# Attention stages of a two-layer decoder: projections seven slots ahead, ScalarE's cast and copies in slots of their own, shift transposes in the other PSUM bank

## The chip, the cores and the metric

The kernel runs on one core of one Trainium2 chip. The metric is the device time of one execution in microseconds. Its engines are TensorE (PE; PEld is its weight load), VectorE (DVE), ScalarE (ACT), GpSimd (POOL) and SyncE (SP), which issues the DMAs here. Each works through its own queue in order; semaphores tie them together.

## The reference

A decoder of two layers over 4 batches of 256 tokens with 128 features, and a context of 256 tokens with 64 features per batch. After each of six sublayers stands `x = layernorm(x + sublayer(x))`:

- layer 0: windowed attention (16 heads of 8, window 16, the first token global), causal self-attention plus cross-attention to the context, an expert-choice mixture of 16 experts
- layer 1: a gated linear recurrence with an MLP, cross-attention to the context, a top-2 mixture of 8 experts

The attention sublayers are what the change touches:

```python
scores = einsum("bqhd,bkhd->bhqk", q * scale, k)   # windowed, causal or full
attn = softmax(scores)
x = layernorm(x + einsum("bhqk,bhkd->bqhd", attn, v).reshape(...) @ w_o + b_o)
```

## The kernel before

One function, `attention_pipeline`, builds both attention stages from a list of jobs. A job is one attention of one batch: stage one has 12 (four windowed, LOCAL; then for each batch a CAUSAL and a FULL one whose results are added), stage two has four (FULL). Every engine runs the same loop over numbered *slots*; job n starts at slot 16n, and each step of a job has an offset from it. In a slot an engine does the steps that fall there, in the order written, and semaphores make it wait. So the offsets are a schedule written by hand, which sets the order of each queue, but no times.

The steps of one job, with the lines of the profile:

- QK (L752, L753), eight slots before the start (`PRE`): the projections of q and k into bank M0. One slot later, QKE: ScalarE reads them out (L896, L897) and casts them to bf16 (L902) in the same slot.
- GpSimd splits the rest into further bf16 terms (L661 to L672, `S_PARTS`), and SP copies the six terms into the stack of the job (L628, three groups, `S_STACK`).
- V (slot 4, L772): the values into bank M1; VectorE adds the bias one slot later (VE, L981).
- From slot 16: one unit of row maxima per slot, on TensorE (L832) and VectorE (L1052). In slot 32 VectorE turns the maxima into two bf16 terms (nml, L1041 and L1043).
- SHIFT (slot 34): TensorE transposes nml into M1 (L761); a slot later ScalarE copies it (L908) and SP sends it into the stack by two DMAs (L616), behind the stack copies of later jobs in its queue.
- From slot 38: one head per slot: scores (L836), the exponential on ScalarE (L940), masks on GpSimd (L702) or VectorE (L990), and the product with the values (L877) from slot 43. Before the first head TensorE runs three fillers (L498, matmuls without use) and waits for the shift's DMAs.
- EV (slot 57): ScalarE copies the sums out of their bank (L932). OTT (59): TensorE transposes them into M0 (L791), one slot later VectorE divides (L1000, L1002) and, in the second job of a pair, adds (L1007). YT (61): transposes of y (L799), after two fillers; ScalarE copies yT (L917). OUT (63): output projection into M1 (L740); VectorE adds the residual and takes statistics (L1016, L1022, L1024) in slot 64, GpSimd the root (L721, L723) in 65, VectorE norms in 66 (L1032). X1T (67): the normed rows are transposed into M0 (L781), and ScalarE copies them in 68 (L924). The second stage's projections, or the router's logits two slots after X1T (L1744), read them.

Modulo 16, steps of different jobs fall into one slot: EV of one job and QKE with its cast of another into slot 9, the statistics of one and nml of another into slot 0, the shift into 2, X1T into 3, V into 4.

M0 and M1 are PSUM banks 6 and 7. Their uses are sorted by slot, and each use waits for the read-out of the one before. Three banks (two in stage two) take maxima, two (three) take scores. A side object adds steps: in stage one `ClassToken` (the global token, and the loads of stage one), in stage two `Router`.

Of the kernel before, what the change touches and what calls it, by code (L numbers as in the profile page):

```python
# [13 lines left out]
BF16 = mybir.dt.bfloat16  # L14
# [7 lines left out]
HEADS, HD = 16, 8  # L22
WIN = 16
P = 128
# [420 lines left out]
S_OUT, S_QK, S_QKE, S_SPLIT = 63, 0, 1, 3  # L445
S_SHIFT, S_V, S_VE = 34, 4, 5
S_MAX, S_HEAD = 16, 38
S_X1T = 67
S_EV = 57
S_OTT, S_YT = 59, 61  # L450
# [6 lines left out]
PRE = 8  # L457
# [5 lines left out]
F_FIRST = 12  # L463
# [3 lines left out]
S_LOGITS = (S_X1T + 2, 16 + S_X1T + 2, 32 + S_X1T + 2)  # L467
S_WEIGHTS = 16 + S_X1T + 5
S_COMB = 99
# [44 lines left out]
def attention_pipeline(nc, m, jobs, tag, max_banks, side=None, cleared=False, fill=16, dve_first=False):  # L514
# [6 lines left out]
    ctx = ExitStack()  # L521
    side = side(ctx) if side else None
    NJ = len(jobs)

    start = [16 * n for n in range(NJ)]
# [8 lines left out]
    begin = [start[n] - lead(n) for n in range(NJ)]  # L534
    slots = start[-1] + S_X1T + 3
# [5 lines left out]
    outs = [n for n in range(NJ) if jobs[n].out]  # L541
    out_no = {n: i for i, n in enumerate(outs)}
# [3 lines left out]
    def kept_by(engine, n, heads=HEADS):  # L546
# [7 lines left out]
    m0 = sorted([(begin[n] + S_QK, "qk", n) for n in range(NJ)] + [(start[n] + S_OTT, "ott", n) for n in range(NJ)]  # L554
                + [(start[n] + S_YT, "yt", n) for n in outs] + [(start[n] + S_X1T, "x1t", n) for n in x1ts])
    m1 = sorted([(start[n] + S_OUT, "a_out", n) for n in outs] + [(start[n] + S_SHIFT, "shift", n) for n in range(NJ)]
                + [(start[n] + S_V, "v", n) for n in range(NJ)] + (side.uses if side else []))
    for uses in (m0, m1):
        assert len({slot for slot, _, _ in uses}) == len(uses), "two uses of a shared bank in one slot"
    m0_no = {(s, n): i for i, (_, s, n) in enumerate(m0)}  # L560
    m1_no = {(s, n): i for i, (_, s, n) in enumerate(m1)}

    with ctx:
# [34 lines left out]
        def at(slot, offset):  # L598

            return start.index(slot - offset) if slot - offset in start else None  # L600

# [45 lines left out]
        def _(pool):  # L647
# [57 lines left out]
            for slot in range(slots):  # L705
# [11 lines left out]
                n = at(slot, S_OUT + 2)  # L717
# [10 lines left out]
        def _(pe):  # L728
            t = nc.tensor
            for slot in range(slots):  # L730
                if side:
                    side.tensor(pe, slot)
                n = at(slot, S_OUT)
# [21 lines left out]
                if n is not None:  # L755
                    u = m1_no["shift", n]
                    if u:
                        pe.wait_ge(m1_read, u)
                    pe.wait_ge(nm_split, 2 * n + 2)
                    for q in range(QT):  # L760
                        ins = t.transpose(M1[0:2 * HEADS, q * 64:(q + 1) * 64].bitcast(BF16), m.nml[n % 2][:, q, :],  # L761
                                          m.identb[:, :])
                    ins.then_inc(m1_full, 1)
# [10 lines left out]
                n = at(slot, S_X1T)  # L774
# [8 lines left out]
                n = at(slot, S_OTT)  # L783
# [9 lines left out]
                n = at(slot, S_YT)  # L793
# [91 lines left out]
        def _(act):  # L885
            s = nc.scalar
            for slot in range(slots):
# [3 lines left out]
                if n is not None:  # L891
                    j = jobs[n]
                    act.wait_ge(m0_full, m0_no["qk", n] + 1)
                    if n >= 2:
# [3 lines left out]
                                 bias=j.cols[1]).then_inc(m0_read, 1)  # L898
                    act.wait_ge(m0_read, m0_no["qk", n] + 1)
# [4 lines left out]
                if n is not None:  # L904
                    act.wait_ge(m1_full, m1_no["shift", n] + 1)
                    if n >= 2:
                        act.wait_ge(shift[(n - 2) % 4], 32 * ((n - 2) // 4 + 1))
                    s.copy(m.nmT[n % 2][:, :], M1[0:2 * HEADS, 0:P].bitcast(BF16)).then_inc(m1_read, 1)  # L908
                    act.wait_ge(m1_read, m1_no["shift", n] + 1)
                    s.sem_inc(nmT_in, 1)  # L910
                n = at(slot, S_YT + 1)
# [8 lines left out]
                n = at(slot, S_X1T + 1)  # L920
# [22 lines left out]
        def _(dve):  # L943
# [22 lines left out]
            for slot in range(slots):  # L966
# [24 lines left out]
                n = at(slot, S_OTT + 1)  # L991
# [17 lines left out]
                n = at(slot, S_OUT + 1)  # L1009
# [16 lines left out]
                n = at(slot, S_OUT + 3)  # L1026
# [30 lines left out]
def layer0_attention(nc, m, dram):  # L1057
# [17 lines left out]
    attention_pipeline(nc, m, jobs, "l0_", max_banks=3, side=lambda ctx: ClassToken(nc, m, dram, ctx), fill=F_FIRST)  # L1075
# [1017 lines left out]
```

## Time and profile before

| | us |
|---|---|
| timed runs (3) | 613.61, 627.54, 632.29; median 627.54 |
| profiled execution, its own time | 621.31 |
| its span, first to last instruction | 619.6 |
| first attention stage in it | about 0 to 273 |
| second attention stage in it | about 425 to 545 |
| mean granted TensorE clock | 0.911 of full speed |

Times in rows are microseconds from the start of the span. A row of the page or of a view names line, engine and operation, and what it writes and reads. "Idle before" is time in which the engine had nothing running, with the instruction that ended it.

### The profile page before, as it was taken

The numbers are of one execution on the slowest core, as the hardware profiler recorded it, in microseconds if no ns is written. First come the engines' busy times: TensorE is split into PE (matmuls) and PEld (weight loads), VectorE is DVE, ScalarE is ACT, GpSimd is POOL, SyncE is SP. The second block draws the span as 40 slices with busy tenths as digits, with TensorE's granted clock in tenths as the row PEclk, the third lists the DMA queues.
The fourth block names the chain that finished last, engine by engine and source line by source line (L and its number), as shares of the span: only waits on it lengthen the run. The fifth ranks groups of instructions, "written<-read, shape, count | busy, mean of one in ns | idle before, by whom it ended". The sixth has DMA issues, their size and how long they took to land. (4 is left out here: it accounts for less than half of the span.)

```text
span 619.6 us, 10513 instructions
## 1 busy us (share of the span) xinstructions
PE 508.2 (82%) x3848; PEld 241.4 (39%) x3848; DVE 382.4 (62%) x876; ACT 221.8 (36%) x447; POOL 182.3 (29%) x296
## 2 busy tenths in 40 slices
PE   3899988879889898852499957785989889799994
PEld 2435443333333333321149843363333333344441
DVE  7656757675675768147965678644578842255574
ACT  2214453444656556711012114222036645222221
POOL 7636365662473622125000024101533000000000
PEclk9999998997999999877689988895998986679998
DMA  7321021344411100025040021000311000514200
GB/s 229 87 61 52 4 60 46 87 124 135 139 54 52 36 19 3 3 62 246 2 137 1 3 69 84 0 2 18 93 44 54 3 3 0 159 47 143 63 17 17
DMA packets 26899, 38.03 MB, mean 61 GB/s; under 512 B 3648, under 2 KB 19520, under 8 KB 26464
## 3 DMA queue, kind: packets, MB, share of 16 engines
q1 hardware_dynamic: 26848, 37.36, 20.2%
q8 instruction: 31, 0.51, 0.3%
q14 instruction: 20, 0.16, 0.1%
HBM read 23.91 MB, written 0.59 MB: 40 GB/s over the span
## 5 line engine op out<-in xcount | busy, mean ns | idle before, releaser
L1052 DVE TENSOR_REDUCE nmax<-bank 128x2 f32<-128x512 f32 (+2 forms) x240 | 145.8, 626 | 82.2 <-PE bank L832 38.4
L940 ACT ACTIVATE arena<-bank 128x512 f32<-128x512 f32 (+2 forms) x256 | 130.1, 524 | 139.6 <-PE bank L836 100.0
L498 PE MATMUL bank<-causal_qk,identb 128*128 128x512 bf16 x309 | 98.7, 424 | 28.9 <-DVE moe_top L1330 16.0
L836 PE MATMUL bank<-arena 64*128 64x256 bf16 (+2 forms) x512 | 88.4, 266 | 1.5 <-ACT arena L940 1.5
L832 PE MATMUL bank<-arena 62*128 62x256 bf16 (+2 forms) x512 | 86.2, 260 | 3.8 <-DVE nmax L1052 3.1
L877 PE MATMUL bank<-arena 128*32 128x256 f32 (+4 forms) x1088 | 76.7, 362 | 7.3 <-ACT arena L940 4.4
L832 PEld LDWEIGHTS bank<-arena 62*128 62x128 bf16 x512 | 30.2, 95 | 68.6 <-issue 49.1
L498 PEld LDWEIGHTS bank<-causal_qk,identb 128*128 128x128 bf16 x309 | 28.2, 107 | 67.9 <-issue 41.5
L702 POOL TENSOR_SCALAR_AFFINE_SELECT arena<-arena 128x256 f32<-128x256 f32 x64 | 25.7, 409 | 58.7 <-ACT arena L940 58.0
L836 PEld LDWEIGHTS bank<-arena 64*128 64x128 bf16 x512 | 30.8, 95 | 20.3 <-issue 10.1
L877 PEld LDWEIGHTS bank<-arena 128*32 128x32 f32 x1088 | 21.7, 111 | 34.6 <-issue 21.1
L661 POOL TENSOR_TENSOR arena<-qk,arena 128x512 bf16<-128x512 f32 x15 | 17.5, 1164 | 53.1 <-ACT arena L902 53.1
L1976 DVE TENSOR_TENSOR arena<-bank,arena 128x512 f32<-128x512 f32 x24 | 16.6, 691 | 24.8 <-ACT arena L1946 24.6
L1946 ACT ACTIVATE arena<-bank 128x512 f32<-128x512 f32 x24 | 14.3, 597 | 44.5 <-PE bank L1908 44.5
L721 POOL TENSOR_SCALAR veps<-mv 128x2 f32<-128x2 f32 x12 | 2.7, 221 | 86.4 <-DVE mv L1024 86.4
L1907 PE MATMUL bank<-xT,fcw 128*128 128x512 f32 x48 | 26.4, 634 | 0.0
L1908 PE MATMUL bank<-xT,fcw 128*128 128x512 f32 x48 | 25.7, 617 | 0.0
L1914 PE MATMUL bank<-arena,fcw 128*128 128x512 f32 x48 | 24.5, 594 | 0.4 <-DVE arena L1982 0.4
L1200 POOL TENSOR_TENSOR rstd<-veps,eps 128x4 f32<-128x4 f32 x2 | 2.1, 1026 | 74.2 <-DVE veps L1440 74.2
L1893 POOL TENSOR_TENSOR rstd<-veps,eps 128x4 f32<-128x4 f32 x2 | 2.0, 1008 | 72.7 <-DVE veps L1993 72.7
L752 PE MATMUL bank<-xT,h 128*128 128x256 f32 x32 | 12.5, 475 | 11.2 <-DVE h L398 9.9
L1491 POOL TENSOR_TENSOR rstd<-veps,eps 128x4 f32<-128x4 f32 x6 | 7.1, 1182 | 43.2 <-DVE veps L1678 29.0
(284 smaller groups left out, 822.2 us busy)
## 6 DMA issues: line engine op xcount, KB each, us to landing
arena<-arena SPq DMA_DIRECT2D x96, 128.0 KB, 2.4
fcw<-in_fc1T SPq DMA_DIRECT2D x16, 256.0 KB, 3.4
arena<-in_fc2T SPq DMA_DIRECT2D x1, 4096.0 KB, 14.4
arena<-comb_rows SPq DMA_DIRECT2D x16, 256.0 KB, 5.3
fcw<-in_last SPq DMA_DIRECT2D x1, 2304.0 KB, 8.6
arena<-pos_rows SPq DMA_DIRECT2D x16, 128.0 KB, 2.9
arena<-comb_rows SPq DMA_DIRECT2D x16, 128.0 KB, 5.1
w<-in_w SPq DMA_DIRECT2D x1, 1216.0 KB, 6.2
```

Source lines behind the costliest of these rows:

```text
L498: nc.tensor.matmul(bank[:, :], m.identb[:, :], m.causal_qk[:, 0:4, :], start=True, stop=True)
L661: g.tensor_tensor(parts[:, 4], src, parts[:, 0], ALU.subtract).then_inc(split, 1)
L702: g.affine_select(out=part, in_=part, compare_op=ALU.is_ge, fill=0.0, base=0, pattern=[[0, 2], [1, P]], channel_multiplier=-1).then_inc(ke ...
L832: mins = t.matmul(mout[:, i, :], stack_rows(m, nm, h0 + i, 0, MAX_ROWS)[:, qt * P:(qt + 1) * P], stack_rows(m, nm, h0 + i, 1, MAX_ROWS)[:, ...
L836: sins = t.matmul(sout[i], stack_rows(m, nh, h, 1, SCORE_ROWS)[:, i * P:(i + 1) * P], stack_rows(m, nh, h, 0, SCORE_ROWS)[:, spans[i][0]:s ...
L877: ins = t.matmul(PV[n % len(PV)][32 * i:32 * i + 32, lo + a:lo + b], m.vaug[n % 4][:, k, h, :], m.prob[h % 8][:, o0 + a - q0:o0 + b - q0], ...
L940: s.activation(m.prob[h % 8][:, 0:w], score_bank(n, h)[:, 0:w], ACT.Exp).then_inc(exps, 1)
L1052: v.tensor_reduce(m.nmax[n % 2][:, qt, h0:h0 + nh], MX[c % NMX][:, 0:nh * (k1 - k0)].rearrange("p (h k) -> p h k", h=nh), AX.X, ALU.max, n ...
L1907: t.matmul(B[k][:, :], w1[:, f * P:(f + 1) * P], x5T[:, 512 * c:512 * c + 512], start=True, stop=True)
L1908: t.matmul(B[k + 1][:, :], w3[:, f * P:(f + 1) * P], x5T[:, 512 * c:512 * c + 512], start=True, stop=True).then_inc(hg_mm, 1)
L1914: t.matmul(ACC[c][:, :], w2[:, f, :], hid[u % 2], start=(f == 0), stop=(f == HT - 1)).then_inc(o_mm, 1)
L1976: v.tensor_tensor(sil[u % 2], B[k + 1][:, :], sil[u % 2], ALU.mult).then_inc(gs_in, 1)
```

## The change

All in `attention_pipeline` and its constants:

- QK comes seven slots before the start instead of eight (`PRE`), so in slot 9 modulo 16. QKE stays one slot behind, in 10, and the cast gets a slot of its own behind that, in 11 (`S_HIGH`). EV stays in 9. The offsets of the splitting and of the stack copies from QK are the same, so all of them come one slot later.
- V moves from offset 4 to 7, its read-out from 5 to 8.
- The shift's transposes and their copy use M0 instead of M1; their slots stay.
- The steps at the end of a job are now a tuple per job. `FAR`: OTT 60, YT 62, OUT 65, norm 69, X1T 71 (before: 59, 61, 63, 66, 67). `NEAR` has the old offsets and is used for the first job of stage one (`tight`), whose X1T the fifth job reads right after it.
- The router's steps are counted from the new X1T; its transposition (`S_COMB`) moves from 99 to 101.

```diff
@@ -8,6 +8,7 @@
 import concourse.bass as bass
 from concourse import mybir
+from collections import namedtuple
 from contextlib import ExitStack
 F32 = mybir.dt.float32
@@ -442,19 +443,20 @@
-S_OUT, S_QK, S_QKE, S_SPLIT = 63, 0, 1, 3
-S_SHIFT, S_V, S_VE = 34, 4, 5
+S_QK, S_QKE, S_HIGH, S_SPLIT = 0, 1, 2, 3
+S_SHIFT, S_V, S_VE = 34, 7, 8
 S_MAX, S_HEAD = 16, 38
-S_X1T = 67
 S_EV = 57
-S_OTT, S_YT = 59, 61
+Chain = namedtuple("Chain", "ott yt out norm x1t")
+OTT, YT, OUT, NORM, X1T = range(5)
+NEAR, FAR = Chain(59, 61, 63, 66, 67), Chain(60, 62, 65, 69, 71)
 S_FIRST = 4
 F_STACK, F_FILL, F_SHIFT, F_OTT, F_YT = 3, 2, 3, 1, 2
-PRE = 8
+PRE = 7
 S_STACK = [(3, (0,)), (5, (4, 1, 3)), (8, (2, 5))]
 F_EXPERT = 1
 F_LAST, F_NORM, F_GATED = 8, 12, 8
@@ -464,9 +466,9 @@
 S_CLS = (1, 5, 38, 42, 46)
 FC_PARTS = 16
 S_PICK = 50
-S_LOGITS = (S_X1T + 2, 16 + S_X1T + 2, 32 + S_X1T + 2)
-S_WEIGHTS = 16 + S_X1T + 5
-S_COMB = 99
+S_LOGITS = tuple(16 * n + FAR.x1t + 2 for n in range(3))
+S_WEIGHTS = 16 + FAR.x1t + 5
+S_COMB = 101
 S_LOADS = list(range(96, 96 + 2 * (FC_PARTS + 3), 2))
 F_ROUTE = 18
 WARM = 8
@@ -511,7 +513,7 @@
                 v.memset(heads[:, k, :, u, :], 1.0).then_inc(sem, 1)
-def attention_pipeline(nc, m, jobs, tag, max_banks, side=None, cleared=False, fill=16, dve_first=False):
+def attention_pipeline(nc, m, jobs, tag, max_banks, side=None, cleared=False, fill=16, dve_first=False, tight=False):
@@ -532,13 +534,14 @@
         return -S_FIRST if jobs[n].out_of is not None and jobs[n - 1].out_of is None else PRE
     begin = [start[n] - lead(n) for n in range(NJ)]
-    slots = start[-1] + S_X1T + 3
+    slots = start[-1] + FAR.x1t + 3
     B = m.bank
     NMX, NST = max_banks, 5 - max_banks
     MX, ST, PV, M0, M1 = B[0:NMX], B[NMX:5], B[5:6], B[6], B[7]
     unit_base = [sum(len(j.units) for j in jobs[:n]) for n in range(NJ + 1)]
     outs = [n for n in range(NJ) if jobs[n].out]
+    steps = [NEAR if tight and n == 0 else FAR for n in range(NJ)]
     out_no = {n: i for i, n in enumerate(outs)}
     masked = {FULL: [], CAUSAL: [(h, "pool") for h in range(HEADS)],
               LOCAL: [(h, ("pe", "pool", "pe", "dve")[h % 4]) for h in range(HEADS)]}
@@ -551,10 +554,10 @@
     x1ts = [n for n in outs if jobs[n].out["xT"] is not None]
-    m0 = sorted([(begin[n] + S_QK, "qk", n) for n in range(NJ)] + [(start[n] + S_OTT, "ott", n) for n in range(NJ)]
-                + [(start[n] + S_YT, "yt", n) for n in outs] + [(start[n] + S_X1T, "x1t", n) for n in x1ts])
-    m1 = sorted([(start[n] + S_OUT, "a_out", n) for n in outs] + [(start[n] + S_SHIFT, "shift", n) for n in range(NJ)]
-                + [(start[n] + S_V, "v", n) for n in range(NJ)] + (side.uses if side else []))
+    m0 = sorted([(begin[n] + S_QK, "qk", n) for n in range(NJ)] + [(start[n] + steps[n].ott, "ott", n) for n in range(NJ)]
+                + [(start[n] + steps[n].yt, "yt", n) for n in outs]
+                + [(start[n] + S_SHIFT, "shift", n) for n in range(NJ)] + [(start[n] + steps[n].x1t, "x1t", n) for n in x1ts])
+    m1 = sorted([(start[n] + steps[n].out, "a_out", n) for n in outs] + [(start[n] + S_V, "v", n) for n in range(NJ)] + (side.uses if side else []))
     for uses in (m0, m1):
         assert len({slot for slot, _, _ in uses}) == len(uses), "two uses of a shared bank in one slot"
     m0_no = {(s, n): i for i, (_, s, n) in enumerate(m0)}
@@ -598,6 +601,11 @@
         def at(slot, offset):
             return start.index(slot - offset) if slot - offset in start else None
+
+        def late(slot, step, more=0):
+
+            found = [n for n in range(NJ) if start[n] + steps[n][step] + more == slot]
+            return found[0] if found else None
         def early(slot, offset):
@@ -714,7 +722,7 @@
                     n = early(slot, offset)
                     if n is not None:
                         splitting(n, step)
-                n = at(slot, S_OUT + 2)
+                n = late(slot, OUT, 2)
                 if n is not None and jobs[n].out:
                     i = out_no[n]
                     pool.wait_ge(var_ready, i + 1)
@@ -730,7 +738,7 @@
             for slot in range(slots):
                 if side:
                     side.tensor(pe, slot)
-                n = at(slot, S_OUT)
+                n = late(slot, OUT)
                 if n is not None and jobs[n].out:
                     u = m1_no["a_out", n]
                     if u:
@@ -753,14 +761,12 @@
                     t.matmul(M0[:, SEQ:2 * SEQ], j.w[1], j.kvT[0:j.rows, sl], start=True, stop=True).then_inc(m0_full, 1)
                 n = at(slot, S_SHIFT)
                 if n is not None:
-                    u = m1_no["shift", n]
-                    if u:
-                        pe.wait_ge(m1_read, u)
+                    pe.wait_ge(m0_read, m0_no["shift", n])
                     pe.wait_ge(nm_split, 2 * n + 2)
                     for q in range(QT):
-                        ins = t.transpose(M1[0:2 * HEADS, q * 64:(q + 1) * 64].bitcast(BF16), m.nml[n % 2][:, q, :],
+                        ins = t.transpose(M0[0:2 * HEADS, q * 64:(q + 1) * 64].bitcast(BF16), m.nml[n % 2][:, q, :],
                                           m.identb[:, :])
-                    ins.then_inc(m1_full, 1)
+                    ins.then_inc(m0_full, 1)
                 n = at(slot, S_V)
                 if n is not None:
                     j = jobs[n]
@@ -771,7 +777,7 @@
                         lo = j.b * SEQ + k * P
                         ins = t.matmul(M1[:, k * D:(k + 1) * D], j.kvT[0:j.rows, lo:lo + P], j.w[2], start=True, stop=True)
                     ins.then_inc(m1_full, 1)
-                n = at(slot, S_X1T)
+                n = late(slot, X1T)
                 if n is not None and n in x1ts:
                     pe.wait_ge(m0_read, m0_no["x1t", n])
                     if n == NJ - 1:
@@ -780,7 +786,7 @@
                     for q in range(QT):
                         ins = t.transpose(M0[:, q * P:(q + 1) * P], jobs[n].out["y"][:, QT * jobs[n].b + q, :], m.ident[:, :])
                     ins.then_inc(m0_full, 1)
-                n = at(slot, S_OTT)
+                n = late(slot, OTT)
                 if n is not None:
                     pe.wait_ge(m0_read, m0_no["ott", n])
                     keep_warm(nc, m, M0, F_OTT)
@@ -790,7 +796,7 @@
                             c = 2 * q + g
                             ins = t.transpose(M0[:, c * P:(c + 1) * P], m.ot[:, g, q * P:(q + 1) * P], m.ident[:, :])
                     ins.then_inc(m0_full, 1)
-                n = at(slot, S_YT)
+                n = late(slot, YT)
                 if n is not None and jobs[n].out:
                     pe.wait_ge(m0_read, m0_no["yt", n])
                     keep_warm(nc, m, M0, F_YT)
@@ -896,19 +902,21 @@
                     s.activation(m.qk32[n % 2][:, 0:SEQ], M0[:, 0:SEQ], ACT.Identity, bias=j.cols[0], scale=SCALE)
                     s.activation(m.qk32[n % 2][:, SEQ:2 * SEQ], M0[:, SEQ:2 * SEQ], ACT.Identity,
                                  bias=j.cols[1]).then_inc(m0_read, 1)
+                n = early(slot, S_HIGH)
+                if n is not None:
                     act.wait_ge(m0_read, m0_no["qk", n] + 1)
                     if n >= 2:
                         act.wait_ge(stack[(n - 2) % 4], 16 * TERMS * ((n - 2) // 4 + 1))
                     s.copy(m.qkl[n % 2][:, 0], m.qk32[n % 2][:, :].rearrange("p (c t) -> p c t", c=2)).then_inc(high_in, 1)
                 n = at(slot, S_SHIFT + 1)
                 if n is not None:
-                    act.wait_ge(m1_full, m1_no["shift", n] + 1)
+                    act.wait_ge(m0_full, m0_no["shift", n] + 1)
                     if n >= 2:
                         act.wait_ge(shift[(n - 2) % 4], 32 * ((n - 2) // 4 + 1))
-                    s.copy(m.nmT[n % 2][:, :], M1[0:2 * HEADS, 0:P].bitcast(BF16)).then_inc(m1_read, 1)
-                    act.wait_ge(m1_read, m1_no["shift", n] + 1)
+                    s.copy(m.nmT[n % 2][:, :], M0[0:2 * HEADS, 0:P].bitcast(BF16)).then_inc(m0_read, 1)
+                    act.wait_ge(m0_read, m0_no["shift", n] + 1)
                     s.sem_inc(nmT_in, 1)
-                n = at(slot, S_YT + 1)
+                n = late(slot, YT, 1)
                 if n is not None and jobs[n].out:
                     act.wait_ge(m0_full, m0_no["yt", n] + 1)
                     if out_no[n]:
@@ -917,7 +925,7 @@
                     s.copy(m.yT[:, :], M0[:, 0:SEQ]).then_inc(m0_read, 1)
                     act.wait_ge(m0_read, m0_no["yt", n] + 1)
                     s.sem_inc(yT_in, 1)
-                n = at(slot, S_X1T + 1)
+                n = late(slot, X1T, 1)
                 if n is not None and n in x1ts:
                     act.wait_ge(m0_full, m0_no["x1t", n] + 1)
                     b = jobs[n].b
@@ -988,7 +996,7 @@
                     dve.wait_ge(exps, 16 * n + h + 1)
                     part = m.prob[h % 8][:, 0:QT * LW].rearrange("p (k c) -> p k c", k=QT)
                     v.tensor_tensor(part, part, m.local_keep[:, :, :], ALU.min).then_inc(kept_dve, 1)
-                n = at(slot, S_OTT + 1)
+                n = late(slot, OTT, 1)
                 if n is not None:
                     j = jobs[n]
                     dve.wait_ge(m0_full, m0_no["ott", n] + 1)
@@ -1006,7 +1014,7 @@
                     if j.adds:
                         link(v.tensor_tensor(m.y[n % 2][:, :, :], m.y[n % 2][:, :, :], m.y[(n - 1) % 2][:, :, :], ALU.add))
                     v.sem_inc(y_ready, 1)
-                n = at(slot, S_OUT + 1)
+                n = late(slot, OUT, 1)
                 if n is not None and jobs[n].out:
                     j = jobs[n]
                     o, i = j.out, out_no[n]
@@ -1023,7 +1031,7 @@
                     for q in range(QT):
                         ins = v.bn_aggr(m.mv[:, q, :], m.stats[:, q, :])
                     ins.then_inc(var_ready, 1)
-                n = at(slot, S_OUT + 3)
+                n = late(slot, NORM)
                 if n is not None and jobs[n].out:
                     j = jobs[n]
                     dve.wait_ge(rstd_ready, out_no[n] + 1)
@@ -1072,7 +1080,7 @@
                 out=dict(w=w128(m, "self_o"), bias="self_o", x=m.x[1], y=m.x[2], xT=None, cls=False, wait=b + 1))
         j.out_of = b + 1
         jobs.append(j)
-    attention_pipeline(nc, m, jobs, "l0_", max_banks=3, side=lambda ctx: ClassToken(nc, m, dram, ctx), fill=F_FIRST)
+    attention_pipeline(nc, m, jobs, "l0_", max_banks=3, side=lambda ctx: ClassToken(nc, m, dram, ctx), fill=F_FIRST, tight=True)
 def layer1_cross(nc, m, router):
```

## Rows read from the trace of the kernel before

**Rows 1.** The page, busy time of each engine, share of the span, instructions.
```profile
PE 508.2 (82%) x3848; PEld 241.4 (39%) x3848; DVE 382.4 (62%) x876; ACT 221.8 (36%) x447; POOL 182.3 (29%) x296
```
**Rows 2.** Two cycles of stage one: length, then busy time (instructions), clock, DMA.
```profile
core 0: us, PE busy (x) PEld busy (x) DVE busy (x) ACT busy (x) POOL busy (x), PEclk, DMA share, GB/s
186.70:203.60 16.90, 15.44 (x155) 6.13 (x153) 10.24 (x23) 11.28 (x22) 5.15 (x6) 1.00 0.18 48
203.60:222.90 19.30, 16.29 (x169) 7.24 (x166) 14.84 (x34) 9.84 (x22) 13.08 (x25) 1.00 0.16 42
```
**Rows 3.** TensorE's waits, 35 to 273 us: us in total, times, longest.
```profile
PE bank L791 <- ACT ot L932: 5.3, 8, 0.7
PE bank L740 <- ACTq L919: 4.6, 6, 0.8
PE bank L781 <- DVE x L1032: 4.6, 4, 1.5
```
**Rows 4.** TensorE's waits, 425 to 545 us.
```profile
PE bank L740 <- ACTq L919: 3.5, 4, 1.1
PE bank L832 <- DVE nmax L1052: 2.2, 9, 0.5
PE bank L781 <- DVE x L1032: 2.2, 3, 0.9
```
**Rows 5.** X1T: TensorE's wait at 48.4 to 83.9 us; a later one, by time.
```profile
PE bank L781 <- DVE x L1032: 0.7, 1, 0.7
...
100.93 0.41 PE L781 MATMUL bank<-ident,x 128*128 128x128 f32 x2 [1.51 <-DVE x L1032]
```
**Rows 6.** TensorE's waits in the drain of stage one, 264 to 273 us.
```profile
PE bank L740 <- ACTq L919: 0.6, 1, 0.6
PE bank L791 <- ACT ot L932: 0.4, 1, 0.4
```
**Rows 7.** Instructions by time, cast to OUT: start, us, engine, line, [idle before].
```profile
206.99 0.62 ACT L902 CAST arena<-qk 128x512 bf16<-128x512 f32 x1
...
207.52 0.58 ACT L932 COPY ot<-bank 128x512 f32<-128x512 f32 x1
...
208.15 0.66 PE L791 MATMUL bank<-ident,ot 128*128 128x128 f32 x4 [0.74 <-ACT ot L932]
...
210.70 0.60 PE L498 MATMUL bank<-causal_qk,identb 128*128 128x512 bf16 x2 [0.32 <-DVE y L1002]
...
213.19 0.68 PE L740 MATMUL bank<-w,yT 128*128 128x128 f32 x4 [0.84 <-ACTq L919]
```
**Rows 8.** One shift by time; last, the weight loads' waits of the whole span.
```profile
198.72 0.28 PE L761 MATMUL bank<-identb,nml 128*32 128x128 bf16 x2
...
200.31 1.14 SPq L616 DMA_DIRECT2D arena<-nmT  x2
...
200.49 0.71 PE L772 MATMUL bank<-w,xT 128*128 128x128 f32 x4
...
203.10 0.09 PEld L832 LDWEIGHTS bank<-arena 62*128 62x128 bf16 x1 [0.42 <-DMA arena<-nmT]
...
PEld bank L832 <- DMA arena<-nmT: 2.5, 5, 0.7
```
**Rows 9.** SP's issues by time: start, us from the first to the last.
```profile
212.73 4.45 SPq L628 DMA_DIRECT2D arena<-arena  x5
219.12 1.14 SPq L616 DMA_DIRECT2D arena<-nmT  x2
```
**Rows 10.** TensorE in chosen stretches: length, busy (instructions), granted clock, DMA.
```profile
98.80:102.80 4.00, 2.49 (x28) 1.00 0.15 41
102.80:106.20 3.40, 3.40 (x29) 0.50 0.00 0
...
143.70:150.60 6.90, 6.90 (x44) 0.51 0.46 153
...
505.50:522.60 17.10, 16.61 (x88) 0.50 0.01 2
```
**Rows 11.** The fillers ahead of the first maximum, by time.
```profile
20.67 2.75 PE L498 MATMUL bank<-causal_qk,identb 128*128 128x512 bf16 x12
```

## The prediction

> **What bounds the kernel now.** I read the page's busy line first [rows 1]: TensorE is busy for 82% of the span and VectorE, next, for 62%. Then two job cycles of the first attention stage [rows 2] (a cycle is the 16 slots in which one job's heads run): TensorE is busy for 15.4 of 16.9 us and for 16.3 of 19.3, while VectorE reaches 14.8 and ScalarE 11.3 at most. So a cycle ends by TensorE's own queue, and what can be won is the time in which that queue stands at a wait. The waits of TensorE in the first stage [rows 3] and in the last [rows 4] name them: L791, the transposes of the attention output (slot OTT), on ScalarE's copy of it; L740, the output projection (OUT), on ScalarE's copy of yT; L781, the transposes of the normed rows (X1T), on VectorE's norm. Together they are 5.3 + 4.6 + 4.6 + 3.5 + 2.2 = 20.2 us. Each comes once per job, with 0.4 to 1.5 us.
>
> The profiled execution took 621.31 us, its span 619.6; the three timed runs lie at 613.61, 627.54 and 632.29, so it is 1% under their median and within their spread. I sum against 621.3. A change of under 2% (12.4 us) can hardly be told from none with such a spread.
>
> **The waits that go.** For every job but the first, OTT comes one slot later with EV (the copy it waits for) where it was; YT keeps its distance to OTT; OUT has three slots after YT where it had two; the norm has four slots after OUT where it had three; X1T has two after the norm where it had one. Not won are the first job's X1T, 0.7 us [rows 5], since that job keeps the old steps, and the drains, where the slots between hold nothing: 0.6 us of L740 and 0.4 us of L791 in the first stage's [rows 6], and the same two numbers in the last stage's, the 0.4 not counted above. Left to win: OTT 5.3 - 0.4 = 4.9, OUT 4.6 + 3.5 - 1.2 = 6.9, X1T 4.6 + 2.2 - 0.7 = 6.1; together **17.9 us**.
>
> How OTT's wait comes about is seen in one cycle [rows 7]: in a single slot ScalarE runs the read-out of the projections, the cast (from 206.99, 0.62) and EV (from 207.52, 0.58), and L791 stands 0.74 us until EV ends at 208.10. With EV alone in slot 9, the read-out in 10 and the cast in 11, EV ends before the read-out starts.
>
> **What of it is given back.** First, YT: where two attentions are added, VectorE needs reciprocal, two products and the sum after OTT, and YT's filler then already waits 0.32 us for it [rows 7]. OTT to YT stays two slots, so an earlier OTT (0.7 us) only finds the same chain there: in the three such jobs outside the drain 3 x 0.7 = 2.1 us come back (0 to 2.1).
>
> Second, the shift. Its transposes (L761), ScalarE's copy (L908), two DMA issues (L616) and their landing have to end before the first score of the next job. That chain runs from 198.72 to 203.10, 4.4 us, in one job [rows 8], and TensorE, after all its work and the three fillers, still waits 0.42 us for it. V (L772, from 200.49, 4 instructions of 0.27 us started 0.1 to 0.2 apart, some 0.48 us) lay beside this chain and now comes in slot 7, behind it. Where the chain ends last, V is no longer hidden. Its price is 0.48 us in a job without slack and nothing in one with it. The trace shows five jobs whose weight loads wait for that DMA, 2.5 us together [rows 8], so 5 x 0.48 = 2.4 us, and some 0.6 us for two jobs whose slack X1T's own move takes away: **3.0 us** (0 to 7.2, if all 15 jobs pay). The Trainium skill speaks against this move: by DMA: Bandwidth & Descriptors, Rules for kernel authors, a transfer is issued early, computing goes on, and its semaphore is waited for late, as its fixed cost then lies under work. The change takes work out from between issue and wait; by that rule it is the first rival, at its upper end.
>
> Third, the queue of SP. The last two of six stack copies of the job after next (L628) stand before the shift's pair (L616) in SP's order; in [rows 9] five L628 issues end at 217.18 and L616 starts at 219.12, 1.94 us of margin. They follow GpSimd's splitting, which follows the cast, and the cast now comes two slots later: 2.1 to 2.4 us by cycles of 16.9 and 19.3 us over 16 slots [rows 2]. Put in order with the durations (EV 0.58, read-out 0.9, an exponential after each, all before the cast now), the cast starts only 1.1 us later than 206.99, as its own slot was the crowded one; the shift's copy comes earlier by OTT's and OUT's waits, 0.74 and 0.84 [rows 7]. That is 2.7 us against 1.94 in the worst kind of job, and less where no OUT lies between. Ten jobs have such copies ahead and no slack; 0 to 0.8 us each, I take 0.3: **3.0 us** (0 to 8).
>
> Small things: V of the third job now meets the class token's slot 38 in the other bank and waits for a VectorE copy: 0.5 us, once (0 to 0.7). In the prologue the first cast came before the class token's activations and comes after them now; the twelve fillers ahead of the first maximum, 2.75 us [rows 11], cover the delay of what follows from it. I put nothing; without that cover it costs at most those 2.75 us, once. Shift in bank M0 waits for yT's copy, three slots before: nothing. VectorE's slot 0 loses the residual add and the statistics, which move to slot 2, so that the shift's nml comes sooner; of the 2.2 us that TensorE waits for maxima in the last stage [rows 4] I take 1.0 as gained (0 to 2.2).
>
> **The clock.** In these stages the granted clock falls to its half (1.2 GHz) five times, 34 us in all. Three of these stretches stand in [rows 10]; the other two are like the first, with 3.5 and 3.0 us busy. Ahead of the one at 102.8 TensorE was busy for only 2.49 us of 4, and the longest X1T wait, 1.51 us until 100.93, lies in these 4 us [rows 5]; the falls at 143.7 and 505.5 come in the same way behind an X1T wait. Work done at half speed takes twice as long: the busy 3.40, 6.90 and 16.61 us would be half as much, so the three falls cost up to 13.5 us, and all five up to 16.7. If the X1T waits go, some falls may go. What else thins these stretches stays, and another place may take their role, so I take half of the three: **6.7 us** (0 to 16.7).
>
> Sum: gained 17.9 + 1.0 + 6.7 = 25.6; given back 2.1 + 3.0 + 3.0 + 0.5 = 8.6; net 17.0. 621.3 - 17.0 = **604 us**, 2.7% less.
>
> **The rivals.**
> - *The shift transfer takes over, and the clock falls stay.* V's 0.48 us is paid by all 15 jobs (7.2 us), and the X1T transposes (seven of 0.41 us, 2.9) [rows 5] likewise, as nothing else lies beside the transfer: 621.3 - 17.9 - 1.0 + 2.1 + 0.5 + 7.2 + 2.9 = 615 us. For it speaks the 0.42 us wait in [rows 8], a case with V still there; against it, that ten jobs show no such wait. [...] Chance 0.30.
> - *SP's queue holds the shift back (slower).* The mechanism is the third one above. If the stack copies reach SP late by the full two slots (2.4) while the shift comes earlier by every wait removed before it (0.74 + 0.84 + 1.5), then 5.5 - 1.9 = 3.6 us are waited in each of ten jobs: 36 us. Without clock gain and with the other losses that is 621.3 - 18.9 + 36 + 2.6 = 641 us. It decides against the change from 2.9 us per job on (16.3 us of net gain without clock and 12.4 of the bound, over ten jobs). For it: GpSimd's splitting is a chain without pause behind the cast. Against it: the cast's own slot gets shorter, as worked out. Chance 0.10.
> - *X1T too late for its reader.* The projections of the second batch's self-attention (job 6) start at slot 89, and the x1T they read is now turned in slot 87 and copied in 88, four later. A late copy costs at most half a slot, 0.5 us by [rows 2], in three jobs and three logits: 604 + 3 = 607, inside the forecast's range.
> - *Falls and waits all go.* 621.3 - 17.9 - 2.2 - 16.7 = 585 us, if nothing is given back. Chance 0.10 for anything under 596.
>
> **How the numbers follow.** The forecast, 596 to 609 us, has 0.42; under 596, 0.10; the shift taking over, with partial clock gain, 609 to 622, 0.30; 622 to 634, a mild form of the queue rival, 0.08; above, 0.10. Faster by over 2% means under 608.9: 0.52. Within 2%: 0.38. Slower: 0.10. The range from 592 to 624 leaves out about 0.2; its lower end is the forecast with most falls gone and its upper one the queue rival's beginning. Both unknown costs (0 to 7.2 and 0 to 8) lie in it.
>
> **What would show it.** In the profile after, the waits of L740's and L781's successors should be nearly gone outside the first job and the drains, and those of L791's down to the drains. YT's filler should still wait for VectorE's products in the added jobs. Waits of weight loads for the nmT transfer should grow from 2.5 us to some 5 to 8; above 15 the queue rival holds, and SP's L628 would then end right at L616's start. Half-speed time in the two stages should fall from 34 us to 15 or 20. I am wrong if the waits go and the two cycles of [rows 2] stay as long, or if new falls of the clock appear where the shift is waited for.

## The result, and the profile after

The changed kernel takes **601.45 us** (median of ten runs, 600.61 to 603.59) beside 625.13 for the kernel before in the same ten rounds (613.61 to 632.29). The medians differ by 3.8%. Ratios here and below are of those runs alone that lie within 1.5% of the fastest of their kernel in the session, and for the kernel before these are three of its ten: 0.974, 95% interval 0.970 to 0.979, so faster by 2.1 to 3.1% even beside those. The forecast was 604 with a range from 592 to 624. The profiled execution took 601.1 us, its span 599.4, with a mean granted clock of 0.936 (before: 621.31, 619.6 and 0.911).

The page's busy line of the kernel after, beside [rows 1]:
```profile
PE 495.0 (83%) x3848; PEld 237.7 (40%) x3848; DVE 383.0 (64%) x876; ACT 220.4 (37%) x447; POOL 180.8 (30%) x296
```
The same 3848 matmuls are busy for 13.2 us less, and the span is 20.2 us shorter. So most of the gain already stands in TensorE's busy time, which waits are no part of. The next fences show where it comes from.

TensorE's waits in the first stage after (35 to 267 us; L1214 belongs to the work behind it), beside [rows 3]; columns as there:
```profile
PE bank L500 <- DVE y L1010: 4.9, 6, 1.0
PE bank L1214 <- PEq L566: 3.5, 1, 3.5
PE bank L838 <- DVE nmax L1060: 3.2, 8, 0.7
...
PE bank L838 <- DMA arena<-nmT: 2.6, 3, 1.3
...
PE bank L787 <- ACT nmT L916: 0.7, 1, 0.7
...
PE bank L778 <- DVE pre_pcT L428: 0.6, 1, 0.6
PE bank L748 <- ACTq L927: 0.6, 1, 0.6
...
PE bank L797 <- ACT ot L940: 0.4, 1, 0.4
...
PE bank L842 <- DMA arena<-nmT: 0.2, 1, 0.2
```
And in the last stage (415 to 528 us), beside [rows 4]:
```profile
PE bank L838 <- DVE nmax L1060: 3.1, 9, 0.9
PE bank L500 <- DVE y L1010: 2.8, 3, 1.4
...
PE bank L838 <- DMA arena<-nmT: 0.6, 1, 0.6
PE bank L748 <- ACTq L927: 0.6, 1, 0.6
PE bank L842 <- DMA arena<-nmT: 0.5, 1, 0.5
PE bank L787 <- DVE x L1040: 0.2, 1, 0.2
```
L797 is the successor of L791 (OTT), L748 of L740 (OUT), L787 of L781 (X1T). What is left of the first two is the drains' 0.4 and 0.6 of [rows 6]; of the third, the first job's 0.7 [rows 5], which now stands on the copy of the shift, as both use M0, and 0.2. In their place others have grown: YT's filler (L500) on the products y, the first head's scores on the shift's DMA, and the maxima (L838, before L832) on VectorE. Within a slot a head's waits stand ahead of the slot's first matmul, which can be that of the maxima: so a wait of the scores is shown at L838 or at L842 (the scores, before L836).

The two cycles of [rows 2], in the trace after (columns as there):
```profile
180.30:196.50 16.20, 15.24 (x150) 6.00 (x150) 10.63 (x23) 11.15 (x22) 5.09 (x6) 1.00 0.19 51
196.50:215.20 18.70, 16.37 (x170) 7.21 (x170) 14.41 (x33) 9.95 (x22) 13.10 (x25) 1.00 0.16 44
```
These two ran at full clock before and after, and each is shorter by 0.6 to 0.7 us only. In the second, OTT's 0.74 and OUT's 0.84 us [rows 7] went, and YT's filler waits 0.90 for 0.32. So much are the waits worth by themselves, net of what is given back. The larger part came elsewhere. These are the two stages from their first to their last exponential, first before, then after: length, TensorE's busy time (instructions), granted clock, DMA:
```profile
48.40:264.20 215.80, 189.16 (x1956) 0.97 0.20 58
459.40:531.30 71.90, 61.75 (x538) 0.86 0.05 13
```
```profile
47.50:255.70 208.20, 185.44 (x1960) 0.99 0.21 60
450.20:510.20 60.00, 53.21 (x538) 1.00 0.06 15
```
They are 19.5 us shorter together: 12.3 less of busy time (3.7 and 8.5) for the same work, and 7.2 less of idle time. All the rest of the span differs by 0.7. Two stretches after, columns as in the last fences; the second is the only one between these exponentials at half the clock (1.2 GHz), where before there were five of 34 us [rows 10]. (Half the clock is also granted ahead of the last stage's first exponential and in the drains, before and after.)
```profile
166.97:170.97 4.00, 2.23 (x28) 1.00 0.13 35
170.97:174.37 3.40, 3.40 (x26) 0.50 0.43 119
```

### The profile page after: what moved, and what is told of

Its sections match the earlier page's. It is cut to its first block and busy times, and to the rows that moved or that the text cites. A ratio compares the mean times of both kernels' runs of the same rounds, so it can differ in the third digit from the quotient of the medians.

```text
span 599.4 us, 10513 instructions
## 1 busy us (share of the span) xinstructions
PE 495.0 (83%) x3848; PEld 237.7 (40%) x3848; DVE 383.0 (64%) x876; ACT 220.4 (37%) x447; POOL 180.8 (30%) x296
## 5 line engine op out<-in xcount | busy, mean ns | idle before, releaser
L500 PE MATMUL bank<-causal_qk,identb 128*128 128x512 bf16 x309 | 99.4, 428 | 30.6 <-DVE moe_top L1338 16.0
L838 PE MATMUL bank<-arena 62*128 62x256 bf16 (+2 forms) x512 | 85.5, 256 | 12.5 <-DVE nmax L1060 6.3
L842 PE MATMUL bank<-arena 64*128 64x256 bf16 (+2 forms) x512 | 85.2, 256 | 2.2 <-ACT arena L948 1.5
L883 PE MATMUL bank<-arena 128*32 128x256 f32 (+4 forms) x1088 | 72.5, 345 | 8.8 <-ACT arena L948 3.7
L838 PEld LDWEIGHTS bank<-arena 62*128 62x128 bf16 x512 | 29.8, 94 | 77.7 <-issue 45.6
L500 PEld LDWEIGHTS bank<-causal_qk,identb 128*128 128x128 bf16 x309 | 28.7, 109 | 73.4 <-issue 44.9
L842 PEld LDWEIGHTS bank<-arena 64*128 64x128 bf16 x512 | 30.4, 94 | 16.2 <-issue 6.7
L760 PE MATMUL bank<-xT,h 128*128 128x256 f32 x32 | 12.4, 472 | 11.2 <-DVE h L399 9.9
```

The costliest lines, as they stand in the source:

```text
L500: nc.tensor.matmul(bank[:, :], m.identb[:, :], m.causal_qk[:, 0:4, :], start=True, stop=True)
L838: mins = t.matmul(mout[:, i, :], stack_rows(m, nm, h0 + i, 0, MAX_ROWS)[:, qt * P:(qt + 1) * P], stack_rows(m, nm, h0 + i, 1, MAX_ROWS)[:, ...
L842: sins = t.matmul(sout[i], stack_rows(m, nh, h, 1, SCORE_ROWS)[:, i * P:(i + 1) * P], stack_rows(m, nh, h, 0, SCORE_ROWS)[:, spans[i][0]:s ...
L883: ins = t.matmul(PV[n % len(PV)][32 * i:32 * i + 32, lo + a:lo + b], m.vaug[n % 4][:, k, h, :], m.prob[h % 8][:, o0 + a - q0:o0 + b - q0], ...
```

## The experiments

Each was run beside the kernel before, whose medians in three sessions were 622.2, 622.5 and 623.1 us. Lines L... of variants of the kernel after are its own unless said otherwise.

**after_again**: the changed kernel, unaltered, in the last session.

> The changed kernel unaltered, as the measure for the others of this call: 601 to 603 us.

601.48 us (600.98 to 606.50, seven runs), ratio 0.980 (0.976 to 0.984). As expected. Its profiled execution is the 606.5 one: between the exponentials it was granted half the clock at 67.3, 125.4 and 139.0 us, 3.4 us each, where the first profile shows one such stretch, and in the prologue for 6.8 us from 26.4, where the first shows none. So profiles of one and the same kernel differ by 5 us, with TensorE's waits much alike and the clock not, and differences of a few us below are read from medians of runs, and causes from waits.

**far_alone**: the later end steps, without the move of the projections, the cast and V.
```
-PRE = 7
+PRE = 8
-S_QK, S_QKE, S_HIGH, S_SPLIT = 0, 1, 2, 3
+S_QK, S_QKE, S_HIGH, S_SPLIT = 0, 1, 1, 3
-S_SHIFT, S_V, S_VE = 34, 7, 8
+S_SHIFT, S_V, S_VE = 34, 4, 5
```


> The changed kernel with projections, cast and V back where they were (projections eight slots ahead, cast in the read-out's slot, V at offset 4): only the later steps at a job's end and the shift in the other bank are left. If the gain comes from the steps at the end, the waits at OTT, OUT and X1T are as short as in the changed kernel, the clock falls are as few, and the time is 599 to 606 us (V lies beside the shift's transfer again and the stack copies come earlier, so it may even be below 601). If it is the crowded ScalarE slot that cost, OTT waits stay and the time is 610 us or more.

613.2 us (612.7 to 616.0): the first branch of the expectation missed, and the second has the time but not its reason, as OTT's waits did not stay. TensorE's waits in its first stage (35 to 282 us):
```profile
PE bank L838 <- ACT arena L948: 10.7, 8, 1.8
PE bank L500 <- DVE y L1010: 4.4, 6, 1.0
...
PE bank L787 <- DVE x L1040: 1.7, 3, 0.9
...
PE bank L797 <- ACT ot L940: 0.7, 1, 0.7
```
OTT waits for ScalarE only once more, but L838, the first matmul of a slot, now waits for a free score bank, with next to no such wait (0.5 us) in the kernel after. How, is seen in one slot by time:
```profile
111.19 0.62 ACT L910 CAST arena<-qk 128x512 bf16<-128x512 f32 x1
111.72 0.58 ACT L940 COPY ot<-bank 128x512 f32<-128x512 f32 x1
...
112.19 0.71 ACT L948 ACTIVATE arena<-bank 128x288 f32<-128x288 f32 x2
...
112.75 0.27 PE L838 MATMUL bank<-arena 62*128 62x256 bf16 x1 [1.19 <-ACT arena L948]
```
Read-out, cast and EV still follow each other in one slot, and the exponentials that free the score banks queue behind them. With OTT a slot later, TensorE runs on to the next score matmul and waits there, longer. The clock then falls, at 113.9 for 6.8 us and, later, at 131.0 for 13.7, among six falls in this stage.

**qk_alone**: the kernel before, with the projections seven ahead and the cast in its own slot; the end steps stay near (lines are those of the kernel before, up to 2 more).
```
-PRE = 8
+PRE = 7
 (the cast moves out of the read-out's step, to S_HIGH = 2)
```


> The kernel before with only the projections seven slots ahead and the cast in a slot of its own. If the gain comes from the steps at a job's end, only OTT's wait shrinks (4.9 us, of which 2 come back at YT), X1T's and OUT's waits and the falls of the clock stay: 615 to 621 us. If ScalarE's crowded slot was the cause, 607 us or less.

626.4 us (624.5 to 628.6), ratio 1.006 (1.000 to 1.012): no gain, above both branches. Its waits of TensorE in the first stage (35 to 273 us):
```profile
PE bank L781 <- DVE x L1034: 7.8, 4, 2.7
PE bank L498 <- ACT qk L897: 4.8, 5, 1.1
PE bank L740 <- ACTq L921: 4.0, 5, 0.8
```
OTT's wait on EV is gone, but the read-out (slot 10 of the cycle) now comes right ahead of OTT (slot 11) on the same bank, and the filler ahead of OTT waits 4.8 us for it instead of OTT's 5.3 for EV. The X1T waits have even grown, up to 2.7 us, and between the exponentials half the clock is granted in six stretches, some 44 us, among them 10.2 from 103.8 and 17.1 from 513.4.

The two halves alone give 613.2 and 626.4; together they are the kernel v_back (below), 598.6, and with V moved as well the kernel after, 601.5. The parts do not add: each takes away the wait that the other alone brings. The shift's move to M0 is in every variant of the kernel after, so no run shows it alone.

**cast_back**: the kernel after, with the cast in the read-out's slot again.
```
-S_QK, S_QKE, S_HIGH, S_SPLIT = 0, 1, 2, 3
+S_QK, S_QKE, S_HIGH, S_SPLIT = 0, 1, 1, 3
```


> The changed kernel with the cast in the read-out's slot again (slot 10, EV still alone in 9), the projections seven ahead. If it is three ScalarE steps meeting in one slot that cost 12 us when projections, cast and V were all put back, two in a slot cost little: 601 to 604 us, with TensorE's waits for exponentials ahead of maxima at 1 to 3 us. If the cast's own slot is what counts, these waits come to 6 us or more and the time to 607 to 613.

599.8 us (599.3 to 605.9) beside 601.5, a little under the first branch, and TensorE's waits for exponentials ahead of maxima are 0.5 us, not 1 to 3. The cast's own slot is worth nothing that can be measured. As far_alone differs from this kernel only in the projections' slots and V (whose old place is no loss, below), what relieved EV's slot is that read-out and cast left it together; no run moves one of them without the other.

**before_warm**: the kernel before, with four fillers ahead of the wait of X1T (lines after it are 2 more).
```
+                    else:
+                        keep_warm(nc, m, M0, 4)
                     pe.wait_ge(x1_ready...
```


> The kernel before with four fillers (0.85 us at full clock) ahead of X1T's wait: the wait is as long, but TensorE works in it. If X1T's idle wait is what brings the granted clock down, the half-speed time in the two attention stages drops from 34 us to 15 or less and the time by 6 to 13 us, to 608 to 615 us in the profile. If the falls have another cause, or cost nothing since another engine sets the pace, the time stays within 2 us of 621.

611.6 us (609.3 to 616.5), ratio 0.983 (0.976 to 0.990): the time as expected if the waits cost through the clock, but half-speed time falls only from 34 to 27 us, not to 15 or less. OTT and OUT wait no less than before in its first stage:
```profile
PE bank L793 <- ACT ot L934: 6.3, 8, 0.9
PE bank L740 <- ACTq L921: 4.6, 6, 0.8
```
Yet the median is 10.6 us lower. None of the falls at 102.8, 143.7 and 505.5 that stood behind an X1T wait [rows 10] is in this trace. The first fence line below is the place of the longest (length, busy time, granted clock, DMA), now at 2.4 GHz throughout; the second a stretch that still has half of it:
```profile
505.50:522.60 17.10, 15.57 (x143) 1.00 0.01 2
463.00:469.80 6.80, 6.11 (x46) 0.50 0.44 118
```
Matmuls that compute nothing won time in the last stage: from first to last exponential it takes 66.3 us for 71.9, with 6.8 us at half the clock for 20.5, and TensorE is busy for 57.0 us for 61.8, fillers included. In the drain behind it half the clock is granted for 3.4 us instead of 17.1. In the first stage this profile shows other falls for those that went (53.4 for 6.8 us, 138.8 for 3.4, 248.0 for 10.2), and 216.6 us for 215.8: there the fillers alone won nothing. The 5.0 us left of the profiles' 9.8 lie outside both stretches, where the fillers do not stand; how much of that is scatter stays open.

**x1t_early**: the kernel after, with X1T one slot behind the norm again.
```
-NEAR, FAR = ..., Chain(60, 62, 65, 69, 71)
+NEAR, FAR = ..., Chain(60, 62, 65, 69, 70)
```


> The changed kernel with X1T one slot after the norm, as before, and nothing else moved back. If X1T's wait and the falls of the clock behind it were a part of the gain (6.1 us and some 6.7 us by the prediction), TensorE waits 4 to 6 us at X1T again, falls of the clock come back behind it, and the time is 607 to 614. If other work now stands ahead of X1T anyway, it stays at 601 to 603.

609.8 us (606.9 to 612.8): as expected. One slot brings back these waits in the first stage and 1.0 us in the last:
```profile
PE bank L787 <- DVE x L1040: 4.1, 3, 1.5
```
and with them half the clock, as in this stretch and the 4 us ahead of it:
```profile
103.50:107.50 4.00, 2.49 (x40) 0.99 0.16 43
107.50:117.70 10.20, 9.43 (x52) 0.50 0.00 0
```
Half the clock is granted in five stretches of the first stage, 23.8 us, where the kernel after has one of 3.4. Against the kernel after, the waits are 4.9 us more (4.1 + 1.0 - 0.2) and the median 8.3: the waits do not account for it alone, and the clock can bear the rest.

**sp_late**, **sp_late2**: the kernel after, with the last two stack copies of a job three slots later, so that the shift's pair goes ahead of them in SP's queue; in sp_late for every job, in sp_late2 only for jobs with the usual lead (lines past L636 are then one more). The first two lines are sp_late's edit, the last is sp_late2's, which leaves S_STACK alone.
```
-S_STACK = [(3, (0,)), (5, (4, 1, 3)), (8, (2, 5))]
+S_STACK = [(3, (0,)), (5, (4, 1, 3)), (11, (2, 5))]
...
+ found = [n for n in range(NJ) if begin[n] + offset + 3 * (step == 2 and lead(n) == PRE) == slot]
```


> The changed kernel with the last two stack copies three slots later in SP's order, so behind the shift's pair. If SP's queue holds the shift back (five jobs in which L616 starts 0.4 to 1.2 us after ScalarE's copy, 3.4 us together), the waits for the nmT transfer fall from 3.9 us to about 1 and the time to 597 to 599 us. If other work hides it, it stays at 601 to 602.

606.6 us (601.6 to 607.9): missed, by one place. The job with the short lead got its stacks late, and TensorE stood at its first maximum, with little done in the 4 us around and half the clock after:
```profile
PE bank L838 <- DMA arena<-arena: 4.7, 1, 4.7
```
```profile
95.60:99.60 4.00, 0.81 (x10) 1.00 0.40 108
99.60:113.30 13.70, 11.80 (x85) 0.50 0.14 39
```
Elsewhere the waits for the shift were down, to 1.2 us. So sp_late2 leaves that job alone:

> The changed kernel with the last two stack copies three slots later in SP's order, but not for the job whose copies are needed a few slots on, which waited 4.7 us for them in the run before this. If SP's queue holds the shift back, the waits for the nmT transfer fall from 3.9 us to 1 or less and the time to 597 to 599. If not, 601 to 602.

599.5 us (597.7 to 600.7), 2 less than the kernel after and half a us over what was expected; TensorE's waits for nmT fall from 3.9 us to 1.2, its weight loads' at the maxima from 7.5 to 4.0. What they do without is seen in the kernel after by time: SP's queue, and TensorE where it waits.
```profile
117.45 0.59 SPq L264 DMA_DIRECT2D fcw<-in_fc1T  x1
118.09 1.18 SPq L636 DMA_DIRECT2D arena<-arena  x2
119.31 0.60 SPq L264 DMA_DIRECT2D fcw<-in_fc1T  x1
119.95 1.13 SPq L624 DMA_DIRECT2D arena<-nmT  x2
```
```profile
118.35 0.36 ACT L916 COPY nmT<-bank 32x256 bf16<-32x256 bf16 x1
...
121.12 0.82 PE L500 MATMUL bank<-causal_qk,identb 128*128 128x512 bf16 x3
...
123.11 0.28 PE L838 MATMUL bank<-arena 62*128 62x256 bf16 x1 [1.17 <-DMA arena<-nmT]
...
123.43 0.71 PE L778 MATMUL bank<-w,xT 128*128 128x128 f32 x4
```
The copy ends at 118.71, the shift's pair (L624) starts at 119.95 behind two stack copies (L636) and a load of fcw, and TensorE waits 1.17 us. V (L778), which lay beside the transfer before [rows 8], now starts once that wait is over.

**v_back**: the kernel after, with V in its old slots.
```
-S_SHIFT, S_V, S_VE = 34, 7, 8
+S_SHIFT, S_V, S_VE = 34, 4, 5
```


> The changed kernel with V back at offset 4, beside the shift's transfer. If V's loss of cover is a cost (3.0 us by the prediction, waits for the nmT transfer 0.2 us before and 3.9 us after), these waits fall to 2 us or less and the time to 598 to 599. If the waits come from SP's queue alone, they stay and V only moves: 601 to 602.

598.6 us (597.7 to 600.4): as expected; the waits for nmT fall from 3.9 to 1.2 us likewise, the weight loads' from 7.5 to 2.6. Either remedy takes 2 to 3 us. That is the price of V's lost cover and of SP's queue, and it is mostly one wait, not two (all_three, below).

**yt_late**: the kernel after, with YT and OUT a slot later.
```
-NEAR, FAR = ..., Chain(60, 62, 65, 69, 71)
+NEAR, FAR = ..., Chain(60, 63, 66, 69, 71)
```


> The changed kernel with YT three slots after OTT instead of two, OUT three after that, and the norm and X1T where they are. If YT's filler waiting for VectorE's products is what gave OTT's gain back (7.7 us of such waits in the changed kernel, 2.4 of them in the drains), they fall to 3 us and the time to 596 to 599. If a later step takes the wait over, 601 to 603.

597.9 us as the median of three runs (596.06, 597.89, 600.45). A fourth took 2373 us; as one run of the kernel before took 1938 beside it, that is likely not this kernel's doing. The time is as expected, but the waits for y fall only from 7.7 to 5.0 us, not to 3. No half clock is granted between the exponentials. Others wait more instead in the first stage: the products with the values 3.8 us on ScalarE's exponentials (2.9 after), the fillers 2.0 on VectorE's maxima.

**sp2_yt**, **all_three**: sp_late2 and yt_late together; in all_three V is put back as well.

> The changed kernel with the last two stack copies behind the shift (but for the job that needs them at once) and YT one slot later: two single gains of about 2 us each. If they lie at different waits they add: 594 to 597 us. If the one only uncovers the other's wait: 598 to 600.

595.9 us (594.7 to 599.5, six runs), ratio to the kernel before 0.972 (0.967 to 0.977): the gains add, as expected, and this is the lowest median, 0.9% under the kernel after. Its waits in the first stage (35 to 267 us; lines one more) no longer name the shift's DMA among the larger ones:
```profile
PE bank L884 <- ACT arena L949: 3.8, 6, 1.1
...
PE bank L500 <- DVE y L1011: 2.9, 5, 1.0
PE bank L839 <- DVE nmax L1061: 1.7, 5, 0.7
```


> The same with V back at offset 4 as well (alone 3 us below the changed kernel). If V's cover and SP's order are two parts of the same shift chain, V adds under 1 us to the kernel with the other two: 594 to 597. V now stands right behind OUT's read-out in the same bank (slots 2 to 4), so a new wait there could also cost 1 to 2 us per job: 600 or more.

596.5 us (594.7 to 597.2, six runs), as expected: with SP's order mended, V's place adds nothing that can be measured, as both shorten the same wait (TensorE waits 1.6 us for nmT in sp2_yt, 1.1 here).

## Why the prediction held, and where it did not

Against the profiled executions (621.31 and 601.1, 20.2 us less, by the medians 23.7; 17.0 predicted) its terms measure as follows.

- **The waits that go**: predicted 17.9, measured 18.1 (OTT 5.7 to 0.4, OUT 8.1 to 1.2, X1T 6.8 to 0.9). Where they would be left, in drains and the first job, was right too, but for OTT's 0.4 in the last drain, which went as well, and 0.2 at X1T.
- **The clock**: predicted 6.7 of at most 16.7. Between the exponentials the time at half the clock went from 34 to 3.4 us, and TensorE's busy time fell by 12.3: the term's mechanism was right and its size was not. The bound was too high as well: I had taken half of the busy time at half the clock as its cost, which for the 30.0 us of it that went would be 15.0, but the same work saved 12.3, some 0.4 us for each (in before_warm's last stage, too: 13.7 us less at half the clock, 5.6 us shorter). x1t_early (falls return with the X1T waits) shows the link in the first stage; in the last, before_warm (fillers alone) speaks for it, and x1t_early, with 1.0 us of X1T waits there, has no fall. I had taken half of the three falls because another place might take their role; in this profile only one did, in that of after_again three.
- **YT** gives back 3.9 (waits for y from 2.8 + 1.0 to 4.9 + 2.8 us) instead of 2.1, above the bound of 2.1. I counted three jobs of 0.7 us; nine wait after, up to 1.4 us. In the job of [rows 7] it is 2.55 us from OTT to YT's filler before and 2.49 after (202.16 to 204.65): VectorE's chain sets it, and what TensorE saves ahead it waits there; yt_late takes 2.7 us of these waits away.
- **V and SP's queue**: 3.0 + 3.0 predicted; TensorE's waits for nmT rose by 3.7 us (0.2 to 3.9), the weight loads' at the maxima from 2.5 [rows 8] to 7.5, inside the 5 to 8 foreseen. The sum was too high by 2.3 because I added them as two costs: v_back and sp_late2 each take 2.7 us of it, both together (all_three, with YT later) 2.8. The rule of the Trainium skill (DMA: Bandwidth & Descriptors, Rules for kernel authors: issue early, wait late), which spoke against V's move, agrees with v_back, but at 2 to 3 us of price, not at the rival's 7.2. Nor did the queue rival hold: it needed 2.9 us in ten jobs, and SP holds the pair back by 0.5 to 1.2 us in five. X1T was not too late for its reader: the projections (L760, before L752) wait 0.3 us for its copy, as before.
- **VectorE's maxima: this step failed, in its sign.** I had 1.0 us gained, since the residual add leaves slot 0. The waits of L838 for maxima rose from 3.0 us (0.8 + 2.2) to 6.3 (3.2 + 3.1). VectorE's busy time is the same (382.4 and 383.0 us) in a span 20 us shorter, so it is likely that TensorE, no longer held elsewhere, meets VectorE more often. No run shows that, and in which slot it does so no run settles; among the variants the first stage's part lies between 1.7 and 3.2 us.
- **Class V** 0.6 for 0.5.

The sum: 18.1 + 12.3 - 3.9 - 3.7 - 0.6 - 3.3 = 18.9, for 20.2 measured; 0.7 of the rest lies outside the exponentials, and smaller waits moved both ways. The forecast came close in part by luck, because its errors partly cancel: the clock gave 5.6 us more and the transfer took 2.3 less, against 1.8 more for YT and 4.3 (1.0 + 3.3) for the maxima. The reason I gave for OTT's gain was also too wide: I credited EV, the read-out and the cast each in a slot of its own, and cast_back shows that a slot of the cast's own is no part of it. My sign of being wrong, cycles of [rows 2] that stay as long, came near: they won 0.6 to 0.7 us each, and the jobs that won most were those where half the clock had been granted.

## What to carry to other kernels

Before taking a short wait off the busiest engine, look what the granted clock does behind it: here a wait of 0.9 us stood ahead of 17.1 us at half the clock, and four fillers in each such wait came with about half of the whole gain (10.6 us by the medians), of which the last stage's 5.6 us can be followed in the profile. Spreading a crowded slot and moving its reader later belong together; either alone moved the wait to the next reader of that engine's work (the score bank, or the filler ahead of the transposes). When a gate is loosened, put the small transfer that something waits for ahead of bulk copies in its queue: an order of issues that had 1.9 us of margin in one job before [rows 9] had none in five jobs after.

## What the hardware showed that I had not expected

The kernel before scatters from 613.6 to 632.3 us, the one after from 600.6 to 603.6 in the same ten rounds. The profiles show half-speed stretches as what differs between executions of one kernel (one between the exponentials at 601.1 us, three at 606.5), and the mean granted clock of single runs goes the same way: in the last session the kernel before ran from 609.9 us at 0.938 to 629.9 at 0.888. Here the kernel with fewer such stretches is also the steadier one; that the one follows from the other is not shown, as far_alone, with six in its first stage, lay within 3.3 us in four runs. These stretches are long beside the waits ahead of them: in far_alone TensorE waited 1.19 us at 112.75, and half the clock was granted from 113.9 for 6.8 us.
